# Mixture of experts: whole result rows sorted and scattered to the output, the first two tiles' tokens taken by matrix products

**Trace summary.** One profiled execution on the slowest core, in us unless ns is written; L12 is line 12 of the kernel. 1 busy time (PEld: TensorE's weight loads), 2 busy tenths in 40 slices (PEclk: granted clock), 3 DMA queues, 4 the chain that ended last, 5 costly groups with the idle time before them and its releaser, 6 DMA issues.

```text
span 1407.9 us, 33922 instructions
## 1 busy us (share of the span) xinstructions
PE 1174.5 (83%) x14705; PEld 744.3 (53%) x14742; DVE 749.0 (53%) x1570; ACT 540.9 (38%) x941; POOL 314.0 (22%) x424
## 2 busy tenths in 40 slices
PE   7888999899899999999796757666778099999991
PEld 5653222222222236675444646555657099999991
DVE  4367998789799302334587764656247111121112
ACT  2314778567577842115646323222012011111110
POOL 3224101655603040010306011432002400000004
PEclk9999999999899999988695655555558599999996
DMA  8954003003000122000000000000000599888853
GB/s 319 228 160 147 32 22 73 20 22 72 17 30 24 33 76 74 0 1 0 2 0 2 3 2 5 5 5 5 4 7 1 183 383 325 311 310 304 290 186 123
DMA packets 73920, 133.95 MB, mean 95 GB/s; under 512 B 9420, under 2 KB 50956, under 8 KB 67884
## 3 DMA queue, kind: packets, MB, share of 16 engines
q1 hardware_dynamic: 71484, 124.58, 26.8%
q0 software_dynamic: 2288, 7.21, 1.5%
HBM read 107.59 MB, written 24.12 MB: 94 GB/s over the span
## 4 chain that ended last, share of the span: by engine, by line
PE 66%; DVE 14%; issue 7%; POOL 6%; ACT 3%; DMA 3%; SPq 0%; POOLq 0%; DVEq 0%; ACTq 0%
PE ps L1601 12%; PE ps L1266 7%; PE ps L1253 7%; PE ps L1612 6%; PE ps L1194 5%; PE ps L1316 4%; PE ps L1327 4%; DVE arena L1853 3%; PE ps L1206 3%; PE ps L1531 2%; PE ps L1510 2%; DVE arena L1855 2%; DVE arena L1654 2%; PE ps L1362 1%; PE ps L1498 1%
## 5 line engine op out<-in xcount | busy, mean ns | idle before, releaser
L1654 DVE TENSOR_REDUCE arena<-ps 128x1 f32<-128x512 f32 x512 | 327.1, 685 | 56.6 <-PE ps L1194 54.4
L934 ACT ACTIVATE arena<-ps 128x1024 f32<-128x1024 f32 x256 | 247.9, 1022 | 74.3 <-PE ps L1253 74.2
L1601 PEld LDWEIGHTS ps<-arena 128*128 128x128 f32 x1472 | 170.3, 194 | 3.1 <-issue 1.0
L1601 PE MATMUL ps<-arena 128*128 128x128 f32 x1472 | 170.7, 277 | 1.1 <-issue 0.7
L1266 PE MATMUL ps<-arena 128*32 128x512 f32 x1024 | 137.9, 611 | 0.6 <-ACT arena L934 0.6
L1253 PE MATMUL ps<-arena 98*128 98x512 bf16 (+1 forms) x479 | 134.2, 386 | 3.3 <-ACT arena L934 0.7
L2031 DVE TENSOR_TENSOR arena<-ps,arena 128x256 f32<-128x256 f32 x92 | 39.1, 425 | 164.7 <-ACT arena L1121 164.7
L1194 PE MATMUL ps<-arena 64*128 64x512 bf16 (+2 forms) x508 | 115.9, 393 | 9.1 <-DMA arena<-q_rest 5.3
L1121 ACT ACTIVATE arena<-ps 128x256 f32<-128x256 f32 x92 | 35.3, 384 | 207.2 <-PE ps L1601 207.2
L1194 PEld LDWEIGHTS ps<-arena 64*128 64x128 bf16 (+2 forms) x512 | 28.9, 93 | 159.7 <-DVE arena L1654 131.9
L680 POOL TENSOR_TENSOR rstd<-var_eps,minus_half 128x1 f32<-128x1 f32 x64 | 38.6, 604 | 248.0 <-DVE var_eps L1640 247.9
(11 more groups left out here) (233 smaller groups left out, 1673.0 us busy)
## 6 DMA issues: line engine op xcount, KB each, us to landing
arena<-in_ew SPq DMA_DIRECT2D x23, 2048.0 KB, 8.0
arena<-in_ew SPq DMA_DIRECT2D x23, 1024.0 KB, 10.9
arena<-in_x_t SPq DMA_DIRECT2D x4, 2048.0 KB, 14.3
q_main<-arena SPq DMA_DIRECT2D x8, 512.0 KB, 6.0
arena<-q_main SPq DMA_DIRECT2D x8, 512.0 KB, 7.0
av_dram<-arena SPq DMA_DIRECT2D x16, 256.0 KB, 2.0
xs_dram<-arena POOLq DMA_DIRECT2D x1, 2944.0 KB, 13.4
ys_dram<-arena SPq DMA_DIRECT2D x23, 128.0 KB, 10.4
```

Source lines behind the costliest of these rows:

```text
L934: act.activation(prob[:, n % 2, 2 * g:2 * g + 2, :], ps[:, 2 * g:2 * g + 2, :], ACT.Exp, scale=DH ** -0.5).then_inc(exp_out, 1)
L1601: mm = pe.matmul(ps[:, m, (2 * half + i) * ET:(2 * half + i + 1) * ET], ew1[:, slot, c, col:col + P], xst[:, t % 2, c, :], start=(c == 0), ...
L1654: dve.tensor_reduce(mxq[:, m % 2, half, qt, c:c + 1], ps[:, bank, :], AX.X, ALU.max).then_inc(max_out, 1)
```

**Old kernel.**

| what | value |
|---|---|
| median of 3 runs | 1408.05 us |
| the profiled execution, time / span | 1409.67 us / 1407.9 us |
| PE busy over the span | 1174.5 us (83%) |
| granted TensorE clock, mean | 0.84 |
| first expert matmul (L1601) / last (L1612) ends | 1124.79 us / 1377.43 us |
| PE busy, granted clock, DMA, 1160 to 1260 us | 100.00 us, 1.00, 314 GB/s |
| weights of a tile, issue to landing, median | 8.0 us (2048 KB), 10.9 us (1024 KB) |
| sorted rows, tiles 2 to 22 (2688 KB), issue to landing | 18.8 us |
| DMA indirect on GpSimd, return of the rows (L855) | 16 x 986 ns |

**Computes.**

```python
def _L1_ffn_ref(hidden_states, router_w, router_b, w1, w2):   # (4, 512, 256)
    x = hidden_states.reshape(-1, d)
    logits = x @ router_w + router_b
    route = jax.nn.softmax(logits, axis=1)
    max_prob = jnp.max(route, axis=1, keepdims=True)
    max_ind = jnp.argmax(route, axis=1)
    out = jnp.zeros_like(x)
    for e in range(num_experts):
        a, g = jnp.split(x @ w1[e], 2, axis=1)
        y = jax.nn.silu(a) * g @ w2[e]
        out = jnp.where((max_ind == e)[:, None], y, out)
    return (out * max_prob).reshape(b, s, d)
...
h = h + _L1_ffn_ref(_layernorm(h, axis=-1), L1_ffn_router_w, L1_ffn_router_b, L1_ffn_w1, L1_ffn_w2)
```

**Patch.**

`xn` and `h_res` become parts of one row of 514 words, with the router's probability and the token's number behind them. The dispatch scatters this whole row, and SyncE loads whole rows. The last step of an expert tile, a copy, becomes the multiplication by the probability and the addition of the row of h, and GpSimd scatters the finished tile straight to `out` by the token numbers (filling rows carry the number 2,048, which is out of bounds and is dropped). The gather, the last addition and the store are gone. The tokens of tiles 0 and 1 for TensorE come from products of `xn` with matrices of zeros and ones (a one where a token's place is the tile's place) instead of transposes of loaded rows. The numbers of the experts are waited for by a semaphore of their own (`te_ok`). The loads of sorted rows are cut in three: tiles 0 to 1, 2 to 4, and 5 to 22.

```diff
-XS0 = 2
+XS_AT = (0, 2, 5, NET)
+RW = 2 * D + 2
...
-        h_res = sb("h_res", [P, NT, D])
-        xn = sb("xn", [P, NT, D])
+        rows_of_tokens = sb("rows", [P, NT, RW])
+        xn = rows_of_tokens[:, :, 0:D]
+        h_res = rows_of_tokens[:, :, D:2 * D]
+        row_prob = rows_of_tokens[:, :, 2 * D:2 * D + 1].rearrange("p j o -> p (j o)")
+        row_no = rows_of_tokens[:, :, 2 * D + 1:RW].bitcast(U32).rearrange("p j o -> p (j o)")
...
-        zero_row, _ = view(43744, [D])
+        zero_row, _ = view(43744, [RW])
+        zero_no, _ = view(43744 + RW - 1, [1], U32)
...
-        pmax, at = view(at, [NT])
+        psum, at = view(at, [NT])
         cnt, at = view(at, [3, NT, NE])
+        slot_no, at = view(at, [ET])
+        chosen = []
...
-        xs, at = view(at, [NET, D])
+        for i in range(2):
+            chosen.append(view(at + NET * RW - (2 - i) * NT * ET, [NT, ET])[0])
+        xs, at = view(at, [NET, RW])
         xst, at = view(at, [2, FC, ET])
         silu, at = view(at, [2, 2 * ET])
         eu, at = view(at, [2, HC, ET])
         ys, at = view(at, [2, D])
-        yg, at = view(at, [NT, D])
         assert at <= 43744, at
-        xs_dram = nc.dram_tensor("xs_dram", [NET * ET, D], F32, kind="Internal").ap()
-        ys_dram = nc.dram_tensor("ys_dram", [NET * ET, D], F32, kind="Internal").ap()
+        xs_dram = nc.dram_tensor("xs_dram", [NET * ET, RW], F32, kind="Internal").ap()
...
+        def tokens_of(t):
+            return sum(t >= first for first in XS_AT[1:-1])
+
...
-            if stop == 1:
-                sp.wait_ge(at_add, 2 * B)
-            if stop == 2:
-                sp.wait_ge(ffn_add, NT)
...
-                sp.wait_ge(pos_ok, 1)
+                sp.wait_ge(te_ok, 1)
...
+                def load_tokens(i):
+                    tiles = slice(XS_AT[i], XS_AT[i + 1])
+                    if i == 2:
+                        sp.wait_ge(et_mm, 2)
+                    sp.dma_start(xs[:, tiles], sorted_rows[:, tiles]).then_inc(d_xs[i], 16)
+
                 load_weights(0)
                 sp.wait_ge(d_disp, 16 * NT)
-                sp.dma_start(xs[:, 0:XS0], sorted_rows[:, 0:XS0]).then_inc(d_xs[0], 16)
+                load_tokens(0)
                 load_weights(1)
-                sp.dma_start(xs[:, XS0:], sorted_rows[:, XS0:]).then_inc(d_xs[1], 16)
+                load_tokens(1)
                 load_weights(2)
-                for t in range(NET):
-                    if t + NSLOT < NET:
-                        sp.wait_ge(e2_mm, t + 1)
-                        load_weights(t + NSLOT)
-                    sp.wait_ge(e2_out, t + 1)
-                    sp.dma_start(ys_dram[t * P:(t + 1) * P], ys[:, t % 2]).then_inc(d_ys[t % 2], 16)
-                for b in range(B):
-                    sp.wait_ge(fin, 4 * b + 4)
-                    sp.dma_start(out.rearrange("(b f p u) c -> p b f u c", b=B, f=2, u=2)[:, b],
-                                 h_res[:, 4 * b:4 * b + 4, :].rearrange("p (f u) c -> p f u c", u=2)).then_inc(d_out, 16)
-            sp.wait_ge(d_out, 16 * B if stop == 4 else 16)
+                load_tokens(2)
+                for t in range(NET - NSLOT):
+                    sp.wait_ge(e2_mm, t + 1)
+                    load_weights(t + NSLOT)
+                sp.wait_ge(d_ys[0], 16 * ((NET + 1) // 2))
+                sp.wait_ge(d_ys[1], 16 * (NET // 2))
...
+            pool.iota(row_no, pattern=[[S, B], [D, 2], [1, 2]], base=0, channel_multiplier=2).then_inc(row_no_ok, 1)
...
-                pool.dma_start(xs_dram.rearrange("(t p) n -> p t n", p=P), zero_row.unsqueeze(1).broadcast_to([P, NET, D])
+                pstep(pool.memset(zero_no, B * S))
+                pool.dma_start(xs_dram.rearrange("(t p) n -> p t n", p=P), zero_row.unsqueeze(1).broadcast_to([P, NET, RW])
...
+                pool.wait_ge(row_no_ok, 1)
                 for j in range(NT):
                     pool.indirect_dma_start(out=xs_dram, out_offset=IndirectOffsetOnAxis(ap=pos_i[:, j:j + 1], axis=0),
-                                            in_=xn[:, j, :], in_offset=None).then_inc(d_disp, 16)
-                pool.wait_ge(d_ys[0], 16 * ((NET + 1) // 2))
-                pool.wait_ge(d_ys[1], 16 * (NET // 2))
-                for j in range(NT):
-                    pool.indirect_dma_start(out=yg[:, j, :], out_offset=None, in_=ys_dram,
-                                            in_offset=IndirectOffsetOnAxis(ap=pos_i[:, j:j + 1], axis=0)).then_inc(d_yg[j // 4], 16)
+                                            in_=rows_of_tokens[:, j, :], in_offset=None).then_inc(d_disp, 16)
+                for t in range(NET):
+                    pool.wait_ge(d_xs[tokens_of(t)], 16)
+                    pool.wait_ge(e2_out, t + 1)
+                    pool.indirect_dma_start(out=out, out_offset=IndirectOffsetOnAxis(ap=xs[:, t, RW - 1:RW].bitcast(U32), axis=0),
+                                            in_=ys[:, t % 2], in_offset=None, bounds_check=B * S - 1, oob_is_err=False
+                                            ).then_inc(d_ys[t % 2], 16)
...
+                        pe.matmul(ps[:, 1, 0:ET], ones[:, :], tri, start=True, stop=True).then_inc(slot_mm, 1)
...
-                pe.wait_ge(pos_ok, 1)
+                for t in range(2):
+                    for c in range(FC):
+                        for j in range(NT):
+                            pe.wait_ge(chosen_ok, NT * t + j + 1)
+                            mm = pe.matmul(ps[:, 6 + t, c * ET:(c + 1) * ET], xn[:, j, c * P:(c + 1) * P], chosen[t][:, j],
+                                           start=(j == 0), stop=(j == NT - 1))
+                    mm.then_inc(et_mm, 1)
 
                 def turn_tokens(t):
-                    pe.wait_ge(d_xs[t >= XS0], 16)
+                    pe.wait_ge(d_xs[tokens_of(t)], 16)
                     if t >= 2:
                         pe.wait_ge(et_out, t - 1)
                     for c in range(FC):
                         mm = pe.transpose(ps[:, 6 + t % 2, c * ET:(c + 1) * ET], xs[:, t, c * P:(c + 1) * P], ident[:, :])
                     mm.then_inc(et_mm, 1)
 
-                turn_tokens(0)
...
-                    if t + 1 < NET:
+                    if 2 <= t + 1 < NET:
...
+                dve.wait_ge(slot_mm, 1)
+                dve.tensor_copy(slot_no, ps[:, 1, 0:ET])
...
-                step(dve.tensor_reduce(pmax, lexp, AX.X, ALU.add))
-                step(dve.reciprocal(pmax, pmax))
+                step(dve.tensor_reduce(psum, lexp, AX.X, ALU.add))
+                step(dve.reciprocal(row_prob, psum))
...
-                step(dve.tensor_scalar(te_i[:, 0:NET], te[:, 0:NET], float(NE - 1), None, ALU.min))
+                dve.tensor_scalar(te_i[:, 0:NET], te[:, 0:NET], float(NE - 1), None, ALU.min).then_inc(te_ok, 1)
...
+                for j in range(NT):
+                    dve.tensor_scalar(chosen[0][:, j], slot_no, pos[:, j:j + 1], None, ALU.is_equal).then_inc(chosen_ok, 1)
+                for j in range(NT):
+                    dve.tensor_scalar(chosen[1][:, j], slot_no, float(ET), pos[:, j:j + 1], ALU.add, ALU.is_equal).then_inc(chosen_ok, 1)
...
-                    dve.tensor_copy(ys[:, t % 2], ps[:, 4 + t % 2, 0:D]).then_inc(e2_out, 1)
-
-                for j in range(NT):
-                    if j % 4 == 0:
-                        dve.wait_ge(d_yg[j // 4], 64)
-                    dve.scalar_tensor_tensor(out=h_res[:, j, :], in0=yg[:, j, :], scalar=pmax[:, j:j + 1], in1=h_res[:, j, :],
-                                             op0=ALU.mult, op1=ALU.add).then_inc(fin, 1)
+                    dve.wait_ge(d_xs[tokens_of(t)], 16)
+                    dve.scalar_tensor_tensor(out=ys[:, t % 2], in0=ps[:, 4 + t % 2, 0:D], scalar=xs[:, t, 2 * D:2 * D + 1],
+                                             in1=xs[:, t, D:2 * D], op0=ALU.mult, op1=ALU.add).then_inc(e2_out, 1)
```

More of the change, by code:

```diff
@@ L246, in build @@
         consts = sem("consts")
+        row_no_ok = sem("row_no_ok")
         wtok_ok = sem("wtok_ok")
@@ L285, in build @@
         ln1_out = sem("ln1_out")
-        d_out = sem("d_out")
         d_zero = sem("d_zero")
@@ L289, in build @@
         lg_mm = sem("lg_mm")
+        slot_mm = sem("slot_mm")
+        chosen_ok = sem("chosen_ok")
+        te_ok = sem("te_ok")
         hot_ok = sem("hot_ok")
@@ L296, in build @@
         d_ew = [sem(f"d_ew{i}") for i in range(NSLOT)]
-        d_xs = [sem("d_xs0"), sem("d_xs1")]
+        d_xs = [sem(f"d_xs{i}") for i in range(3)]
         et_mm = sem("et_mm")
@@ L305, in build @@
         d_ys = [sem("d_ys0"), sem("d_ys1")]
-        d_yg = [sem(f"d_yg{b}") for b in range(B)]
-        fin = sem("fin")
         d_w = sem("d_w")
```

**Outcome.** Change in run time: -0.98%.

The changed kernel takes 1395.12 us (median of 4 runs, 1389.57 to 1396.34) against 1407.86 us before (4 runs, 1407.05 to 1408.3): ratio 0.9902, 95% interval 0.9876 to 0.9929. The profiled executions have spans of 1407.9 us before and 1393.2 us after, 14.7 us apart.

What follows compares the result with a forecast made beforehand. The prediction saw three stretches: token dispatch, 23 expert tiles bound by TensorE, and the return of the rows. It summed 1408 - 25 (return) + 6 (late start) = 1389 us, with 1382 to 1397 in 8 cases of 10.

Steps and rivals of the forecast that it cites:

- likeliest case: Whole kernel: 1389 us, with 1382 to 1397 in 8 cases of 10; faster by over 0.2% had chance 0.94.
- the two opposite terms: Kernel end and start of the expert stage: 25 us gained at the end, 6 us lost at the start.
- the return of the rows: End of kernel, after the last tile's copy: 30.5 us go, 5.5 us stand in their place; gain 25 us.
- The early start of tile 0 is lost: Start of expert tiles: weights of tile 1 still issued near 1121, so TensorE stalls until about 1134.
- The longer rows cost 4 to 8 us, say 6: Before tile 3: sorted-row reads grow 3.0 to 6.1 MB, costing 8 us; with the stall, 4 to 8 us late.
- the clock: First expert tiles: the stall may lower TensorE's clock, which costs 9.93 - 7.14 = 2.8 us.
- the end of the dispatch: Dispatch of the tokens: the sum has no term for a later end; sixteen scatters had run from 1099.26 to 1120.82.
- 64 products cost 9.93 us: Before tile 0: the products take 9.93 us at the clock of that first group, less once it rises.
- the second step that failed: Tile 0: it starts near 1110 to 1115, held by its weights, no longer waiting for the scatters.
- The way to the other side: Dispatch: 2,056-byte scatters take twice 1.28 us, weights of tile 1 20 us later, end near 1411 us; slower 0.04.

**Why the prediction was right, and where it was off.**

The forecast was 1389 us, 1382 to 1397: 25 us gained at the end, 6 us lost at the start. Measured were 1395.12 us, so the direction and the two opposite terms held, and the kernel is slower than the likeliest case by 6.1 us. In the profiled executions 0.5 us of that stand at the end and 3.8 us at the start; the other 1.8 us are no term of the sum, but the profiled execution of the kernel before, whose 1409.67 us are that much above its median of 1407.86 us.

The main cause of the gain: the return of the rows left the end of the kernel. Before, sixteen gathers, their landing, sixteen additions and the store followed TensorE's end for 30.5 us; now one multiply-add (0.50 us) and one scatter to the output do, 5.9 us in all. 24.5 us are gained, 25 were forecast. With the products (which give tiles 0 and 1 their tokens straight from `xn`, without the way through HBM) put into the kernel before and its return left alone, 30.4 us still followed TensorE's end and the time did not move (ratio 1.0005); with the products taken out of the changed kernel, the end stayed at 5.9 us and the ratio to before was 0.9893, that of the whole change 0.9902.

"The early start of tile 0 is lost": right. Without the products tile 0 started 8.3 us later after the routing, and TensorE ended 0.2 us earlier. The loads behind the dispatch (the scatter of the rows to the sorted array) set the pace, in the kernel before as well: with the products alone its tile 0 began 8.2 us earlier and its tile 2 0.8 us later.

"The longer rows cost 4 to 8 us, say 6": right in mechanism, too small in size. TensorE ended 9.8 us later in the profiled execution. Of that 0.9 us were already there at the end of the routing, where executions differ by more than that anyway, and 8.9 us arose in the expert stage: 7.77 us of waiting before tile 3 and 2.17 us of lower clock behind the wait (9.31 us instead of 7.14 for the multiplication by w1), less 1.03 us by which tile 2 had ended sooner. The forecast had tile 3 start 5 us late and about 1 us more for the clock; counted from the end of the routing tile 3 started 6.7 us late. Its last weights landed at 1168.6 instead of 1158.3, 10.3 us later where 8 were forecast. Of these, 0.9 us are the later end of the routing and 1.1 us the later end of the dispatch, which the forecast put at nothing; that leaves 8.3 us for the longer reads, as forecast. So the terms that were too small are the end of the dispatch and the clock. With 2.3 MB of the rows' reads left out of the changed kernel and nothing else changed, the wait was 0.49 us, the multiplication took 7.38 us, and TensorE ended 8.4 us earlier after the routing.

A smaller part hangs on the wait for the dispatch. With the weights of tile 1 issued ahead of that wait, TensorE ended 2.7 us earlier after the routing. The weights then shared the DMA engines with the scatters, and the dispatch itself was done 6.7 us later.

A step that failed outright is the price of the products: "64 products cost 9.93 us". That was read from a row of 64 records, but a product of these 32-bit values leaves two records in the trace. Line L1596, the 64 products, in the changed kernel (line, engine, operation, shapes, count, busy us, mean ns):

```profile
L1596 PE MATMUL ps<-arena,rows 128*128 128x128 f32 x128 | 16.6, 297 | 8.0 <-DVE arena L2046 8.0
```

16.6 us instead of 9.93. It did no harm because tile 0 then waited 2.8 us more, for its weights. Their landing is the second step that failed: the second part of them was 19.5 us on the way, and tile 0 started at 1119.5 and not between 1110 and 1115. In the kernel before the same part had taken 12.7 us. With the rows short and the products present it took 14.1 us, with the rows long and no products 17.1 us, so most of the difference goes with the longer rows. It travelled beside sixteen scatters of doubled rows, in stretches where the DMA engines were full (share 0.96 to 1.01, 327 to 353 GB/s). The Trainium skill, page "DMA: Bandwidth & Descriptors", section "Issuing engines are not separate DMA queues", says that transfers begun by SyncE, ScalarE or GpSimd all run on the same 16 engines and interleave. By that rule the weights have to share with GpSimd's scatters, and the trace agrees: 19.5 us beside scatters of 2,056-byte rows, 12.7 us beside 1,024-byte ones.

The clock: TensorE had the granted clock 0.50 in the last ten us of the routing, when it was busy for 1.22 us, 1.00 while it worked through tile 0, and 0.79 over the ten us in which it waited for the weights of tile 3, then 0.87 and 1.00. Of its two levels, 1.2 and 2.4 GHz, it thus falls back to the lower one in a wait, and the next tile pays: 9.31 or 10.12 us instead of 7.14. The Trainium skill, page "TensorE: Matmul & The Clock Gate", section "What's actually happening", has the lower clock as the default that activity releases; the trace agrees, with 0.50 while TensorE had little to do and 1.00 in tile 0.

The way to the other side, that a scatter of 2,056-byte rows would take twice as long, did not come: GpSimd issued the sixteen scatters at a pace of (1119.68 - 1100.20) / 15 = 1.30 us against 1.28 us with 1,024-byte rows. The transfers did take longer, 6.7 us from issue to landing against 4.1 us (medians of the sixteen) and 3.2 against 2.4 us for the last, but they overlap each other, so the dispatch was done only 1.1 us later after the routing (23.1 us against 22.0).

What stays open: the lateness is 8.9 us in a single profiled execution. Leaving bytes out and issuing the weights of tile 1 early have the same timed ratio to the kernel before (0.9859), so their ranks come from the traces alone. Both together were not tried.

**What to carry to other kernels.**

When work at the end of a kernel is moved into the loop, look at who carries the data for it: here the last addition needed the row of h beside the token, so twice the bytes stood in the queue ahead of weights that were due, and 8 to 9 of 24.5 us were given back. An operand that comes early is worth nothing while the next one is still issued behind the same wait; ask for every one of the first tiles which load it waits for. The rows of tiles 5 to 22 are needed late but stood just ahead of weights that were needed soon; to issue them behind those weights is the next thing to try, and was not tried here.

**What was not expected of the hardware.**

GpSimd's own time for an indirect scatter did not depend on the row's length: 961 ns median for 128 rows of 2,056 bytes, 960 ns for 1,024 bytes, each with 0.30 us before the next. The landing did: 6.7 us after the issue against 4.1 us, medians.

The stage ahead of the change, where TensorE multiplies by 32x32 blocks, differs from execution to execution: the last routing operation starts at 1098.79 and 1099.73 us in the first two profiles and at 1090.07 to 1094.80 us in the four experiments. The code ahead of the routing is the same in the changed kernel and in that with the weights of tile 1 early (1099.73 and 1094.80 us), and but for one small matmul in the kernel before and in that with the products alone (1098.79 and 1092.13 us). A part arises late, where the granted clock is not the same. Busy time by stretch, 1000 to 1060 us, of the kernel before and then of the changed kernel without products:

```profile
1000.00:1060.00 60.00, 43.35 (x1684) 35.04 (x1685) 27.72 (x69) 8.23 (x23) 0.57 (x1) 0.51 0.03 6
```

```profile
1000.00:1060.00 60.00, 45.12 (x1475) 35.24 (x1467) 33.88 (x93) 9.60 (x28) 4.34 (x7) 0.58 0.03 5
```

The clock was 0.51 in the one and 0.58 in the other. These two kernels also differ in the length of a row, and the same 60 us hold different work in them (1684 and 1475 matmul records). Whether the clock makes the difference or only goes with it was not tested, and the four experiments may have run on another chip than the first two profiles. The difference is as large as those between the experiments, which is why they are read from the end of the routing.
